# Superposition stage of a recommender kernel: the top layer's steps given four ahead and two per quarter, with the low parts on VectorE alone

## What was changed

The order of the buffers in memory changes, so that `top_hi` and `top_lo` no longer reach into the weights of the last state. The last prefetch of an attention operand in the loop of the sync engine, which nothing reads, is left out, and the loads of the top layer's operands stand behind the matmuls of the third state of the last chunk instead of the fourth. Four steps are split ahead of the quarters instead of one, then two per quarter, one in the middle and one at the end; two remain for after the last quarter instead of five. The low part of a step is one VectorE instruction over 1536 columns, where it was 1024 columns on VectorE and 512 on GpSimd.

```diff
--- before.py
+++ after.py
@@ -1272,12 +1272,13 @@
         SLOTS, WIDE = 4, 1 + HALVES
         top_raw = m.sb("top_raw", [P, SLOTS, WIDE, 512])
         top_hi = m.sb("top_hi", [P, SLOTS, WIDE, 512], R32)
+        top_stage = m.sb("top_stage", [P, HALVES, DT, 512])
         top_lo = m.sb("top_lo", [P, SLOTS, WIDE, 512], R32)
-        top_stage = m.sb("top_stage", [P, HALVES, DT, 512])
 
         TOP_BANKS = [[0, 1, 2, 3], [4, 5, 6, 7]]
 
-        STEPS_AT = [(1, 3), (3, 5), (5, 7), (7, 9), (9, 11), (11, KT)]
+        STEPS_AT = [{1: 4, 2: 5}, {1: 6, 2: 7}, {1: 8, 2: 9}, {1: 10, 2: 11}, {1: 12, 2: 13}]
+        AHEAD, LAST = range(4), range(14, KT)
 
         index_landed, strengths_landed = m.sem("index_landed"), m.sem("strengths_landed")
         w_landed = [m.sem(f"w_landed{i}") for i in range(4)]
@@ -1292,7 +1293,7 @@
             "eps_set", "norm_sum", "norm_root", "norm_done", "sup_done"))
         stored = m.sem("stored")
         top_landed = [m.sem(f"top_landed{i}") for i in range(SLOTS)]
-        top_hi_done, top_low_w, top_low_x, top_used = m.sem("top_hi_done"), m.sem("top_low_w"), m.sem("top_low_x"), m.sem("top_used")
+        top_hi_done, top_lo_done, top_used = m.sem("top_hi_done"), m.sem("top_lo_done"), m.sem("top_used")
         top_half, top_staged, top_stored = m.sem("top_half"), m.sem("top_staged"), m.sem("top_stored")
         block = ctx.enter_context(nc.Block())
 
@@ -1341,12 +1342,12 @@
                     c = eng.snap(c2 * 2 + par)
                     for n in range(N):
                         unit(c, par, n, work(c, par, n, 2))
-            top_step(0)
+            for k in AHEAD:
+                top_step(k)
             for n in range(N + 1):
                 def steps(stage):
-                    if stage == 1:
-                        for k in range(*STEPS_AT[n]):
-                            top_step(k)
+                    if stage in STEPS_AT[n]:
+                        top_step(STEPS_AT[n][stage])
 
                 if n < N:
                     work(CH, 0, n, 2)(steps)
@@ -1375,24 +1376,26 @@
             for mat in range(4, 8):
                 sp.wait_ge(w_lo_done, DT * (mat - 3))
                 load_w(mat)
-            with sp.Fori(0, CH) as c:
+            def next_a(c, n):
+                sp.wait_ge(mm_done, c * 8 + (2 * n + 2 + MM))
+                load_a(c if n < 2 else (c + 1) % CH, (n + 2) % N)
+
+            with sp.Fori(0, CH - 1) as c:
                 for n in range(N):
-
-
-                    sp.wait_ge(mm_done, c * 8 + (2 * n + 2 + MM))
-                    load_a(c if n < 2 else (c + 1) % CH, (n + 2) % N)
+                    next_a(c, n)
+            for n in range(N - 1):
+                next_a(CH - 1, n)
 
             sp.wait_ge(mm_done, (CH * N - 2) * 2 + MM)
             for k in range(KT):
                 if k >= SLOTS:
 
-                    sp.wait_ge(top_low_w, k - SLOTS + 1)
-                    sp.wait_ge(top_low_x, k - SLOTS + 1)
+                    sp.wait_ge(top_lo_done, k - SLOTS + 1)
                 sp.dma_start(top_raw[:, k % SLOTS, 0, :], w_top[k]).then_inc(top_landed[k % SLOTS], 16)
                 sp.dma_start(top_raw[:, k % SLOTS, 1:WIDE, :],
                              xT.rearrange("(h k) p t -> k p h t", h=HALVES)[k]).then_inc(top_landed[k % SLOTS], 16)
             for s in range(2):
-                sp.wait_ge(a_landed[s], (CH * 2 + 1) * 32)
+                sp.wait_ge(a_landed[s], (CH * 2 + 1 - s) * 32)
 
         @block.gpsimd
         def _(pool):
@@ -1403,13 +1406,6 @@
                     nc.gpsimd.indirect_dma_start(out=strengths[:, c, f, :], out_offset=None, in_=tables[f],
                                                  in_offset=bass.IndirectOffsetOnAxis(ap=index[:, c, f:f + 1], axis=0)
                                                  ).then_inc(strengths_landed, 16)
-            def top_step(k):
-                pool.wait_ge(top_hi_done, k + 1)
-                nc.gpsimd.tensor_tensor(top_lo[:, k % SLOTS, WIDE - 1, :], top_raw[:, k % SLOTS, WIDE - 1, :],
-                                        top_hi[:, k % SLOTS, WIDE - 1, :].bitcast(F32), ALU.subtract).then_inc(top_low_x, 1)
-
-            for k in range(KT):
-                top_step(k)
 
         @block.scalar
         def _(act):
@@ -1553,8 +1549,8 @@
                 nc.scalar.activation(top_hi[:, k % SLOTS], top_raw[:, k % SLOTS], ACT.Copy).then_inc(top_hi_done, 1)
 
             units(act, unit, magnitude, quarter, top_step)
-            for k in range(*STEPS_AT[N + 1]):
-                if k == STEPS_AT[N + 1][0] + 1:
+            for k in LAST:
+                if k == LAST[0] + 1:
                     sum_of(CH - 1)
                     norm_of(CH - 1)
                 top_step(k)
@@ -1653,6 +1649,7 @@
                 if q == 0:
                     dve.wait_ge(stored, c * 16 + ST)
                 nc.vector.tensor_tensor(sup[:, :, W * q:W * q + W], z[:, 0], z[:, 1], ALU.add).then_inc(r_step, 1)
+                meanwhile(2)
 
             low_a(0, 0)
             for mat in range(8):
@@ -1671,12 +1668,12 @@
                 dve.wait_ge(top_hi_done, k + 1)
                 if k >= SLOTS:
                     dve.wait_ge(top_used, k - SLOTS + 1)
-                nc.vector.tensor_tensor(top_lo[:, k % SLOTS, 0:WIDE - 1, :], top_raw[:, k % SLOTS, 0:WIDE - 1, :],
-                                        top_hi[:, k % SLOTS, 0:WIDE - 1, :].bitcast(F32), ALU.subtract).then_inc(top_low_w, 1)
+                nc.vector.tensor_tensor(top_lo[:, k % SLOTS], top_raw[:, k % SLOTS], top_hi[:, k % SLOTS].bitcast(F32),
+                                        ALU.subtract).then_inc(top_lo_done, 1)
 
             units(dve, unit, magnitude, quarter, top_step)
-            for k in range(*STEPS_AT[N + 1]):
-                if k == STEPS_AT[N + 1][0] + 1:
+            for k in LAST:
+                if k == LAST[0] + 1:
                     norm_of(CH - 1)
                 top_step(k)
 
@@ -1708,8 +1705,7 @@
             with pe.Fori(1, CH) as c:
                 chunk(c, False)
             for k in range(KT):
-                pe.wait_ge(top_low_w, k + 1)
-                pe.wait_ge(top_low_x, k + 1)
+                pe.wait_ge(top_lo_done, k + 1)
                 for h in range(HALVES):
                     if k == 0 and h == 0:
                         pe.wait_ge(r_out, CH * N + OUT)
```

## The computation

```python
# superposition, per token: i, j run over N = 4 states, d over 512 features
R = einsum('bnd,ned->bne', attn_r, int_Wr) - einsum('bnd,ned->bne', attn_i, int_Wi)
I = einsum('bnd,ned->bne', attn_r, int_Wi) + einsum('bnd,ned->bne', attn_i, int_Wr)
phase = arctan2(Ii * Rj - Ri * Ij, Ri * Rj + Ii * Ij)
f = cos(phase) * strength[..., None]
sup_r = einsum('bijd,bjd->bd', f, R)        # sup_i likewise with I
norm = sqrt(sum(sup_r ** 2 + sup_i ** 2, axis=-1, keepdims=True) + 1e-08)
sup_r, sup_i = sup_r / norm, sup_i / norm
...
h = concatenate([z, r_x], axis=1)           # r_x: 1024 x 2048
h = maximum(h @ W_top1 + b_top1, 0.0)       # rows 512 to 2559 of W_top1 meet r_x
```

## Where the time went without the edit

| what | value |
|---|---|
| time, median of 3 (lowest to highest) | 2937.42 us (2933.4 to 2938.31) |
| the profiled execution, and its span | 2939.51 us, 2937.7 us |
| busy share of the span: TensorE, VectorE, ScalarE, GpSimd | 92%, 59%, 40%, 10% |
| granted clock of TensorE over the span | 0.962 |
| the top layer's first and last matmul begin | 2613.6 us, 2728.1 us |
| VectorE begins the five quarters (multiply of line 1623) | 2612.31, 2630.21, 2649.21, 2666.00, 2684.78 us |
| granted clock of TensorE, 2612 to 2622, 2622 to 2650 us | 0.62, 0.82 |

### One profiled run, no edit

One profiled execution on the slowest core, in us unless ns is written; L12 is line 12 of the kernel. 1 busy time (PEld: TensorE's weight loads), 2 busy tenths in 40 slices (PEclk: granted clock), 3 DMA queues, 4 the chain that ended last, 5 costly groups with the idle time before them and its releaser, 6 DMA issues. The chain is left out here.

```text
span 2937.7 us, 36288 instructions
## 1 busy us (share of the span) xinstructions
PE 2702.4 (92%) x13688; PEld 2203.8 (75%) x13688; DVE 1718.7 (59%) x2235; ACT 1166.7 (40%) x1697; POOL 292.9 (10%) x261
## 2 busy tenths in 40 slices
PE   7999899999999899979999998599978998969788
PEld 6888688888888688858888887477766777757666
DVE  5478765754497767542223222577644999987254
ACT  3434464234344553222111111355445656553354
POOL 1220212111210212000000000000004000013000
PEclk9999999999999999989999999799998999988899
DMA  8884759796965689553333233988834111132421
GB/s 294 201 229 165 179 156 253 258 284 161 232 211 145 154 221 245 193 189 153 123 129 129 120 123 131 204 223 210 200 113 155 53 50 57 50 116 99 161 104 40
DMA packets 199070, 478.49 MB, mean 163 GB/s; under 512 B 20082, under 2 KB 87666, under 8 KB 185908
## 3 DMA queue, kind: packets, MB, share of 16 engines
q1 hardware_dynamic: 170336, 359.27, 37.7%
q0 software_dynamic: 22576, 77.94, 14.2%
q10 hardware_dynamic: 6052, 39.85, 3.4%
HBM read 355.37 MB, written 90.18 MB: 152 GB/s over the span
## 5 line engine op out<-in xcount | busy, mean ns | idle before, releaser
L51 PE MATMUL enc_acc<-enc_b_hi,enc_w_hi 128*128 128x512 f32 x1792 | 702.7, 392 | 40.7 <-DVE enc_block L592 24.7
L52 PE MATMUL enc_acc<-enc_b_lo,enc_w_hi 128*128 128x512 f32 x1792 | 699.6, 390 | 0.0
L53 PE MATMUL enc_acc<-enc_b_hi,enc_w_lo 128*128 128x512 f32 x1792 | 699.6, 390 | 0.0
L574 DVE TENSOR_TENSOR enc_w_lo<-enc_w_raw,enc_w_hi 128x1024 fp32r<-128x1024 f32 x224 | 295.6, 1320 | 390.7 <-ACT enc_w_hi L454 390.6
L454 ACT ACTIVATE enc_w_hi<-enc_w_raw 128x1024 fp32r<-128x1024 f32 x224 | 236.7, 1058 | 603.7 <-PE enc_acc L53 481.9
L51 PEld LDWEIGHTS enc_acc<-enc_b_hi,enc_w_hi 128*128 128x128 f32 x1792 | 338.1, 189 | 114.0 <-issue 38.1
L52 PEld LDWEIGHTS enc_acc<-enc_b_lo,enc_w_hi 128*128 128x128 f32 x1792 | 338.1, 189 | 71.1 <-issue 1.0
L53 PEld LDWEIGHTS enc_acc<-enc_b_hi,enc_w_lo 128*128 128x128 f32 x1792 | 337.7, 188 | 70.5
L51 PE MATMUL proj_acc<-proj_s_hi,proj_w_hi 128*128 128x512 f32 x512 | 200.3, 391 | 20.3 <-DVE proj_s_lo L826 20.1
L849 DVE TENSOR_SCALAR proj_stage_d<-proj_acc,proj_b_col 128x512 f32<-128x512 f32 x64 | 43.6, 744 | 289.0 <-PE proj_acc L53 289.0
L52 PE MATMUL proj_acc<-proj_s_lo,proj_w_hi 128*128 128x512 f32 x512 | 200.0, 391 | 0.0
(11 more groups left out here) (195 smaller groups left out, 4541.3 us busy)
## 6 DMA issues: line engine op xcount, KB each, us to landing
enc_w_raw<-in_w_enc SPq DMA_DIRECT2D x296, 512.0 KB, 4.9
enc_w_raw<-in_w_enc POOLq DMA_DIRECT2D x88, 512.0 KB, 7.7
qkv<-proj_stage_d SPq DMA_DIRECT2D x32, 1024.0 KB, 3.9
enc_block<-enc_block POOLq DMA_DIRECT2D x60, 512.0 KB, 12.4
proj_s_raw<-s SPq DMA_DIRECT2D x18, 1024.0 KB, 7.9
sup_a_lo<-attn SPq DMA_DIRECT2D x68, 256.0 KB, 3.2
s<-enc_block SPq DMA_DIRECT2D x64, 256.0 KB, 5.9
qkv<-proj_stage_a ACTq DMA_DIRECT2D x16, 1024.0 KB, 3.9
```

The source lines that it names most:

```text
L51: nc.tensor.matmul(out, ah, bh, start=first, stop=False)
L52: nc.tensor.matmul(out, ah, bl, start=False, stop=False)
L53: return nc.tensor.matmul(out, al, bh, start=False, stop=last)
L574: nc.vector.tensor_tensor(w_lo[:, n % WS], in_slot(raw_index(g, p, i)), w_hi[:, n % WS].bitcast(F32), ALU.subtract).then_inc(w_lo_done, 1)
```

## On the chip

New time over old: 0.9933, so faster.

The changed kernel takes 2917.12 us (median of four runs, 2914.54 to 2921.11) against 2937.86 us in the runs of the kernel before made with it: 20.7 us less, a ratio of 0.9933 with a 95% interval of 0.992 to 0.9946.

The account below looks back on a forecast made before the run. The prediction took the kernel to be bound first by the feeding of TensorE, then by TensorE itself; 4 us of start and about 14 to 17 of feeding, 18 in all, gave 2919 us, range 2912 to 2929.

Parts of the forecast that it names:

- TensorE starts near 2609 instead of 2613.6: Start of the top layer's matmuls: loads issued one state's matmuls (11 us) earlier let TensorE begin sooner, 4 us of start gained.
- VectorE begins the quarters near 2614.5, two later than before: Ahead of the quarters: VectorE, free at 2607.4 us, first makes four low parts, estimated at 1.7 us each for 1536 columns.
- Some 15.6 each: Quarters on VectorE: 10.4 us without low part, 3.4 for two low parts, about 1.8 waiting for ScalarE's copy.
- The fifth ... ends near 2690: Last quarter on VectorE: with no magnitude to begin, it ends near 2690 us.
- TensorE ... has then finished about twelve: At the fifth quarter's end: TensorE, fed two steps per 15.6 us, has finished about twelve of sixteen steps.
- the last steps run off near 2707 to 2710: End of the top layer's matmuls: the last steps run off near 2707 to 2710 us instead of 2728.
- 4 us of start and 14 to 17 of feeding: Whole gain: 4 us from the earlier start and about 14 to 17 from feeding TensorE, 18 in all.
- The way to a slower kernel: Twelve steps beyond the first four: 2 us gaps keep TensorE at half clock, 10.9 us a step, 2971 us; slower 0.04.
- That GpSimd stretched VectorE's instructions: Quarters: some VectorE instructions beside GpSimd stretched to 2.3 us from 1.2; with the change GpSimd is idle.

## Review

### Why the prediction was right

The main cause of the measured outcome: TensorE's sixteen steps of the top layer are fed by VectorE, which has five quarters of superposition to do in the same time, and the end comes when TensorE has run off the steps left at its last wait. Places are counted here from the start of the last unit of superposition that VectorE does ahead of the top layer's steps. Before, that wait ended 94.3 us behind it, with seven steps of 5.45 us left; after the change it ended at 83.0 us with five left. The last matmul moved by 20.6 us, most of it because four steps instead of one are split ahead of the quarters and because GpSimd no longer works beside VectorE, and the measured time fell by 20.7, from 2937.9 to 2917.1 us.

What carries it, each part taken out of the changed kernel alone and read at the last matmul, from one trace each (in three of the eight traces a clock loss of 1.5 to 1.9 us behind the last wait is part of the reading):

- Four steps split ahead of the quarters instead of one: 10.7 us (with one ahead the kernel took 2926.1 us, with two 2922.7).
- Low parts on VectorE alone: 7.6 us (with GpSimd back 2923.5 us). By itself, in the kernel before, it gave 5.3 us (2931.0 us).
- Loads issued one state's matmuls earlier: 3.2 us (with the loads held back until the last state's matmuls are done, 2920.1 us, which the times alone can't tell from 2917.1). The new order of the buffers and the omitted prefetch stayed in that kernel. The order is there so that the high parts of early loads don't fall on weights still in use; early loads in the old order were not tried.
- The second step of a quarter at its end instead of in the middle: 0.5 us, nothing that the times show (2915.3 us with both in the middle).

The sum of the four is 22.0 us against 20.6, so they nearly add up. The omitted prefetch, which no run isolates, is in none of them.

Point by point:

- "TensorE starts near 2609 instead of 2613.6", 4 us gained: it did, the first matmul came 4.4 us earlier against VectorE's work, but the reason given holds for only a part. The prediction put it down to loads issued earlier. With the loads held back the first matmul was still 3.4 us earlier than before; the early loads added 1.0. Of the 3.4, 2.8 are a first copy that began sooner though its load was issued at the same place: the two loads of the attention operand that went out just ahead of it are left out, a term that the prediction doesn't have (no run leaves out these two alone). So the size of this step came out right in part by luck.
- "VectorE begins the quarters near 2614.5, two later than before": 1.7 us later, and the low part of 1536 columns, taken as 1.7 us, took 1.67.
- "Some 15.6 each" for the quarters: 15.7 in three of the first four. The step that missed is the one with the norm, 17.5 us; the reading of an undisturbed quarter left out the 1.3 us that VectorE waits longer there for ScalarE (3.2 us against 1.9), and the norm's own small instructions. The fifth took 12.0 us, where the forecast's figures leave 13.1, and so the two misses cancel in large part.
- "The fifth ... ends near 2690", "TensorE ... has then finished about twelve", "the last steps run off near 2707 to 2710": in the time of the kernel before (3.7 us added) the fifth ended at 2690.6, with about 12.9 steps done, and the last matmul began at 2707.5. Twelve steps done and four left at 5.5 us would have given 2712; the figures of 2707 to 2710 need the 12.4 to 12.9 that the word "about" leaves open.
- The gain was forecast as 4 us of start and 14 to 17 of feeding, which makes 18 to 21, and the low end of that was taken, 18 in all; it was 4.4 and 16.2. Of the 16.2, 9.5 us are shorter gaps and 6.7 us a higher clock. The prediction had no term of its own for the clock, which rose from 0.87 to 0.95 between the first and the last matmul. It needed none where VectorE ends the waits, since there slower matmuls fill time in which TensorE would else be idle; but behind the last wait the 1.5 us lost to the clock in the changed kernel went straight into the time.
- The way to a slower kernel, single steps with a gap behind each at half clock, did not come. Between 2655 and 2675 us of the changed kernel TensorE ran in just this manner, with gaps of 1.8 and 2.4 us, at a granted clock of 1.00. With one step ahead instead of four, where eight such waits of 0.2 to 4.1 us fell into 61 us, the clock over that stretch was 0.94.
- That GpSimd stretched VectorE's instructions was named, but not sized. It is the second largest part, 7.6 us. The profile alone would have misled in the other direction: 26.5 of the 27.7 us that TensorE idled ahead of these matmuls were put down to GpSimd, and without GpSimd only 5 came back, because VectorE's chain stood close behind it.

On the last point the Trainium skill, page "SBUF — State Buffer", section "Who interferes with whom", states that a VectorE instruction with two inputs in SBUF contends with a GpSimd instruction that reads SBUF. The traces agree: with GpSimd's subtractions beside it a VectorE instruction of 0.34 us with two such inputs took up to 1.39 us, and without them 0.35 at most.

### What to carry to other kernels

Where one engine feeds TensorE beside other work, find TensorE's last wait and count the units of work left behind it: the end is that wait plus the units at full pace. Work prepared ahead of the busy stretch takes time off the end, here 3.5 to 3.7 us for each step of 5.5 us; moving it about within the stretch did nothing here. An engine that the waits name as the releaser is worth only its lead over the next one in line, and handing part of an engine's work to a neighbour need not pay: here four subtractions of 1024 columns beside GpSimd took VectorE as long as four of 1536 without it.

### What the runs showed of the hardware that was not expected

Two things stood out in TensorE's granted clock. First, it did not fall with every gap: with waits of 1.8 and 2.4 us between single steps it stayed at 1.00 for 20 us (2655 to 2675 us of the changed kernel), while behind the wait of 6.3 us ahead of the first step it was 0.67 over ten us, that is partly at 1.2 GHz. Second, it did fall behind the third of those short waits: 0.71 in the 5.9 us after the last gap of 1.8 us, a loss of 1.5 us. Likewise it was 0.73 in the changed kernel with a third of each low part given back to GpSimd (gap of 3.2 us), and 0.68 with the loads held back (1.8 us). In the kernel before (1.2 us), with the low parts on VectorE alone in it (2.1 us), and in the changed kernel with one or two steps ahead or with both steps in the middle of a quarter (0.5 us each) the clock behind the last gap was 1.00. What decides between these cases the runs don't settle.

Beside GpSimd's subtractions VectorE's instructions grew by up to a nearly fixed amount, about 1 us, whatever their size: 0.34 us became up to 1.39, and the 512-column multiply of the magnitude went from 0.69 at most to 1.79. GpSimd's subtractions of 512 columns themselves took between 1.30 and 2.33 us.
